# Moving the row scatters of a mixture-of-experts layer between the products of other stages

## The edit

Before, GpSimd scattered rounds 0 and 1 back to back once they were picked, during the shared steps; round 2 two tiles to a weight piece of expert 1; round 3 in one go after those pieces; rounds 4 and 5 one tile to a weight piece of experts 2 and 3, and the other eight tiles in one go after them. Now rounds 0 and 1 go four tiles to a shared step, from step 24 on, each behind a semaphore of that step's products. Rounds 3 to 5 go with the first five pieces of experts 2 to 4, three tiles to a piece and four to the fifth, and the wait for their landing stands behind the fifth piece. The first five pieces of an expert wait for the last up product of the buffer's former expert (`u_done`), the other three for its last down product (`yF_done`). GpSimd's constant tables are made at step 20. The number of rounds that a block's load waits for now counts the non-empty experts ahead of it.

```diff
...
+            dve.scalar_tensor_tensor(out=seen[:, :], in0=nblk[:, :], scalar=0.5, in1=past[:, :], op0=ALU.is_gt,
+                                     op1=ALU.mult).then_inc(tab, 1)
...
+            dve.reduce_sum(by_block[:, 3:4], seen[:, :], AX.X).then_inc(tab, 1)
...
+        SCATTER_AT = COUNT_AT + 2
+        UP_PIECES = 5
...
-                shared(pool, shared_step)
...
+                    if t == ROUTE_AT:
+                        prepare_tables()
+                    if front and t >= SCATTER_AT:
+                        scatter_beside(t)
+                def prepare_tables():
...
-                for k in range(2):
-                    pool.wait_ge(picked, k + 1)
-                    scatter_tiles(k, range(B))
-                    round_landed(k)
+                def scatter_beside(t):
+
+                    k, at = divmod(4 * (t - SCATTER_AT), B)
+                    if at == 0:
+                        pool.wait_ge(picked, k + 1)
+                    pool.wait_ge(yF_done, t - 1)
+                    scatter_tiles(k, (at,))
+                    pool.wait_ge(g_done, t + 1)
+                    scatter_tiles(k, (at + 1,))
+                    pool.wait_ge(hT_lo, t)
+                    scatter_tiles(k, (at + 2,))
+                    pool.wait_ge(hid_done, t + 1)
+                    scatter_tiles(k, (at + 3,))
+                    if t == SCATTER_AT + B // 4:
+                        round_landed(0)
+
+                shared(pool, shared_step)
+                round_landed(1)
...
-                pool.wait_ge(added, NSH)
...
+                def transfers_of(e, c):
+
+                    if e == 1:
+                        return (2 * c, 2 * c + 1)
+                    if e + 1 < TOPK and c < UP_PIECES:
+                        return range(3 * c, 3 * c + (3 if c < UP_PIECES - 1 else 4))
+                    return ()
+
                 for e in range(1, E):
                     if e == 1:
-                        pool.wait_ge(yF_done, NSH)
+                        last = None
+                        pool.wait_ge(u_done, NSH)
                     else:
-                        pool.wait_ge(yF_done, pool.value_load(freed[0:1, e - 2:e - 1], min_val=NSH, max_val=NSH + NBLK))
+                        last = pool.value_load(freed[0:1, e - 2:e - 1], min_val=NSH, max_val=NSH + NBLK)
+                        pool.wait_ge(u_done, last)
                     pool.tensor_tensor(held[:, 14:15], held[:, 0:1], held[:, 1:2], ALU.mult).then_inc(zeroed, 1)
-                    if e == 1:
-                        pool.wait_ge(picked, 4)
-                    elif e + 2 < TOPK:
-                        pool.wait_ge(picked, e + 3)
+                    if e + 1 < TOPK:
+                        pool.wait_ge(picked, e + 2)
                     for c in range(HB):
                         n = (e - 1) * HB + c
                         at = slice(c * PIECE, (c + 1) * PIECE)
+                        if c == UP_PIECES:
+                            if e > 1 and e + 1 < TOPK:
+                                round_landed(e + 1)
+                            if e == 1:
+                                pool.wait_ge(yF_done, NSH)
+                                pool.wait_ge(added, NSH)
+                            else:
+                                pool.wait_ge(yF_done, last)
+                            pool.tensor_tensor(held[:, 15:16], held[:, 0:1], held[:, 1:2], ALU.mult).then_inc(zeroed, 1)
                         pool.wait_ge(ring_in[n % 4], 16 * (n // 4) + 32)
                         pool.tensor_copy(w_hl[0][:, e % 2, at], ring[n % 4]).then_inc(w_hi_pool, 1)
+                        mine = transfers_of(e, c)
+                        scatter_tiles(e + 1, mine[:1])
                         pool.wait_ge(w_hi_pool, n + 1)
                         pool.tensor_tensor(w_hl[1][:, e % 2, at], ring[n % 4],
                                            w_hl[0][:, e % 2, at].bitcast(F32), ALU.subtract).then_inc(w_ready, 1)
-                        if e == 1:
-                            scatter_tiles(2, (2 * c, 2 * c + 1))
-                        elif e + 2 < TOPK:
-                            scatter_tiles(e + 2, (c,))
+                        scatter_tiles(e + 1, mine[1:])
                     if e == 1:
                         round_landed(2)
-                        scatter_tiles(3, range(B))
-                        round_landed(3)
-                    elif e + 2 < TOPK:
-                        scatter_tiles(e + 2, range(HB, B))
-                        round_landed(e + 2)
...
```

More of the change, by code:

```diff
@@ L221, in build @@
         sign = sb("sign", [P, E])
+        seen = sb("seen", [P, E])
         nblk, cumb, base = sb("nblk", [P, E]), sb("cumb", [P, E]), sb("base", [P, E])
@@ L735, in block_columns @@
             dve.reduce_sum(by_block[:, 4:5], past[:, :], AX.X).then_inc(tab, 1)
+            dve.scalar_tensor_tensor(out=seen[:, :], in0=nblk[:, :], scalar=0.5, in1=past[:, :], op0=ALU.is_gt,
+                                     op1=ALU.mult).then_inc(tab, 1)
             dve.tensor_tensor(past[:, :], past[:, :], sign[:, :], ALU.mult).then_inc(tab, 1)
-            dve.wait_ge(tab, 6)
+            dve.wait_ge(tab, 7)
             dve.reduce_sum(by_block[:, 5:6], past[:, :], AX.X).then_inc(tab, 1)
+            dve.reduce_sum(by_block[:, 3:4], seen[:, :], AX.X).then_inc(tab, 1)
             dve.tensor_scalar(by_block[:, 4:5], by_block[:, 4:5], E - 1.0, None, ALU.min).then_inc(tab, 1)
-            dve.wait_ge(tab, 8)
+            dve.wait_ge(tab, 10)
             dve.tensor_scalar(by_block[:, 0:1], by_block[:, 5:6], float(WCOLS), None, ALU.mult).then_inc(tab, 1)
@@ L744, in block_columns @@
             dve.tensor_scalar(by_block[:, 2:3], by_block[:, 4:5], float(D), None, ALU.add).then_inc(tab, 1)
-            dve.tensor_scalar(by_block[:, 3:4], by_block[:, 4:5], 1.0, float(TOPK), ALU.add, ALU.min).then_inc(tab, 1)
+            dve.tensor_scalar(by_block[:, 3:4], by_block[:, 3:4], 1.0, float(TOPK), ALU.add, ALU.min).then_inc(tab, 1)
         def block_rows(pe):
-            pe.wait_ge(tab, 12)
+            pe.wait_ge(tab, 14)
             pe.wait_ge(place, 9)
@@ L1447, in _ @@
-                pool.tensor_copy(row_of[:, :], row_i[:, :]).then_inc(tables, 1)
-                pool.wait_ge(xg_zero, 16 * NZERO)
+                    if t == ROUTE_AT:
[3 more added lines that the diff above has]
+                def prepare_tables():
+                    pool.memset(flat(runT), 1.0).then_inc(zeroed, 1)
+                    pool.memset(ones, 1.0).then_inc(zeroed, 1)
+                    pool.iota(lim_i[:, :], [[P, E]], base=0, channel_multiplier=0).then_inc(zeroed, 1)
+                    pool.iota(row_i[:, :], [[0, 1]], base=0, channel_multiplier=1).then_inc(zeroed, 1)
+                    pool.memset(sign[:, :], 1.0).then_inc(zeroed, 1)
+                    pool.memset(lim_f[:, 0:1], -1.0).then_inc(zeroed, 1)
+                    pool.wait_ge(zeroed, 6)
+                    pool.memset(runT[:, :, 0:1], 0.0).then_inc(tables, 1)
+                    pool.tensor_copy(lim_f[:, 1:E], lim_i[:, 1:E]).then_inc(tables, 1)
+                    pool.affine_select(out=tri, in_=ones, compare_op=ALU.is_ge, fill=0.0, base=-1,
+                                       pattern=[[1, P]], channel_multiplier=-1).then_inc(tables, 1)
+                    pool.memset(sign[:, :].rearrange("p (e two) -> p e two", two=2)[:, :, 1], -1.0).then_inc(tables, 1)
+                    pool.tensor_copy(row_of[:, :], row_i[:, :]).then_inc(tables, 1)
+                    pool.wait_ge(xg_zero, 16 * NZERO)
```

## What the kernel has to compute

```python
shared_out = _silu_and_mul(xf @ shared_w1.T) @ shared_w2.T
logits = xf @ gate_w.T
probs = jax.nn.softmax(logits.astype(jnp.float32), axis=-1)
routing_weights, selected = jax.lax.top_k(probs, TOP_K)
combine = jnp.zeros((T, E), jnp.float32).at[jnp.arange(T)[:, None], selected].add(routing_weights)
gate_up = jnp.einsum('th,eoh->teo', xf, w1)
act = _silu_and_mul(gate_up)
moe_out = jnp.einsum('te,tei,ehi->th', combine, act, w2)
return (moe_out + shared_out).reshape(B, S, Hd)
```

## The kernel as it stood

| what | value |
|---|---|
| median time of 3 runs | 1961.34 us |
| the profiled execution's own time (its span) | 1992.2 us |
| TensorE busy | 1891.5 us, 95% |
| VectorE, ScalarE, GpSimd busy | 51%, 43%, 51% |
| scatters (L1455) | 96, 93.9 us busy on GpSimd |
| gathers onto the residual (L1492) | 80, 124.0 us busy on GpSimd |

### One profiled run, no edit

How to read it: one execution, slowest core, us unless ns; L and a number is a source line. 1 busy time by engine, 2 the same in 40 slices (tenths; PEclk the granted TensorE clock), 3 DMA queues, 4 the chain that set the end, 5 groups by cost and what they waited for, 6 DMA issues and landing times. The chain is left out here.

```text
span 1992.2 us, 39273 instructions
## 1 busy us (share of the span) xinstructions
PE 1891.5 (95%) x11084; PEld 1697.3 (85%) x11085; DVE 1021.5 (51%) x2201; ACT 859.9 (43%) x1880; POOL 1024.6 (51%) x1080
## 2 busy tenths in 40 slices
PE   5999999999999999999889987888999999999997
PEld 4888888888888888888778976778999999999896
DVE  4644444444566566665676454334444444444443
ACT  4654444444566575665564102222333333333332
POOL 5544444442444544444583042776444333488887
PEclk9999999999999999999999989989999999999999
DMA  9777766668678778767362355766555444599999
GB/s 327 237 247 232 230 227 226 228 217 290 243 266 277 260 269 301 262 247 250 118 214 96 96 178 184 249 219 202 139 144 153 129 131 130 146 219 226 204 212 259
DMA packets 235905, 422.49 MB, mean 212 GB/s; under 512 B 41232, under 2 KB 98320, under 8 KB 235792
## 3 DMA queue, kind: packets, MB, share of 16 engines
q1 hardware_dynamic: 119408, 310.79, 47.1%
q10 hardware_dynamic: 95904, 59.15, 10.6%
q0 software_dynamic: 20480, 51.13, 10.3%
HBM read 276.13 MB, written 144.83 MB: 211 GB/s over the span
## 5 line engine op out<-in xcount | busy, mean ns | idle before, releaser
L1133 PE MATMUL bank<-w_hi,xT 128*128 x1776 | 479.2, 332 | 4.7 <-DVE xT L1727 3.4
L994 PE MATMUL bank<-w_hi,xT 128*128 128x512 f32 x1024 | 357.1, 410 | 7.5 <-DMA xT<-xT_att 5.4
L1133 PEld LDWEIGHTS bank<-w_hi,xT 128*128 128x128 f32 x1776 | 318.7, 190 | 12.6 <-issue 7.9
L1399 POOL TENSOR_TENSOR rr<-rr,expo 128x4 f32<-128x4 f32 x128 | 129.0, 1008 | 341.0 <-DVE rr L1623 340.5
L1133 PE MATMUL bank<-w_lo,xT 128*128 x888 | 288.3, 325 | 1.1 <-issue 1.1
L1143 PE MATMUL bank<-w_hi,hT 128*128 x666 | 231.8, 403 | 10.9 <-DVE hT L613 7.5
L994 PEld LDWEIGHTS bank<-w_hi,xT 128*128 128x128 f32 x1024 | 194.9, 190 | 51.5 <-issue 7.8
L1727 DVE TENSOR_TENSOR xT<-bank,xT 128x512 fp32r<-128x512 f32 x111 | 76.8, 692 | 268.7 <-ACT xT L1314 228.3
L1018 PE MATMUL bank<-w_hi,xT 128*128 128x256 f32 x1024 | 208.7, 289 | 0.0
L994 PE MATMUL bank<-w_lo,xT 128*128 128x512 f32 x512 | 204.0, 399 | 0.0
L1041 PE MATMUL bank<-w_hi,oT 128*128 128x512 f32 x512 | 193.3, 418 | 0.0
(11 more groups left out here) (242 smaller groups left out, 4066.1 us busy)
## 6 DMA issues: line engine op xcount, KB each, us to landing
xT<-xT_att SPq DMA_DIRECT2D x126, 512.0 KB, 5.0
w_hi<-w_split SPq DMA_DIRECT2D x64, 512.0 KB, 6.3
w_lo<-w_split SPq DMA_DIRECT2D x64, 512.0 KB, 7.2
rows_flat<-blank SPq DMA_DIRECT2D x111, 264.0 KB, 5.2
raw<-in_weights SPq DMA_DIRECT2D x82, 276.0 KB
w_split<-w_hi SPq DMA_DIRECT2D x64, 276.0 KB, 3.5
w_split<-w_lo SPq DMA_DIRECT2D x64, 276.0 KB, 3.8
xT<-xT_ffn SPq DMA_DIRECT2D x32, 512.0 KB
```

Source lines behind the costliest of these rows:

```text
L994: last = pe.matmul(bank[par][:, :], xT[:, par, a, c * P:(c + 1) * P], w_hl[w][:, fw, c * 512:(c + 1) * 512], start=n == 0, stop=n == 11)
L1133: last = pe.matmul(out_[:, 0:I], xT[:, par, a, c * P:(c + 1) * P], flat(w_hl[w])[:, bass.ds(at + (c * CW + half_ * (I + E)), I)], start=n ...
L1399: pool.tensor_tensor(rr[:, :], rr[:, :], expo[:, :], ALU.pow).then_inc(pw_done, 1)
```

## Measured

The edit saved 0.81% of the run time.

The changed kernel takes 1945.07 us (median of 4 runs, 1943.97 to 1947.13) against 1962.34 us before (1958.82 to 1963.6): a ratio of 0.9919, with an interval of 0.9906 to 0.9933. That is 17 us, where 36 were forecast. Its profiled execution has a span of 1942.2 us, like its timed runs. The trace of before that is shown above had 1992.2 us; all 28 timed runs of that kernel in this study lie between 1955.67 and 1964.65 us. So the first question is what an ordinary execution of it looks like.

What follows compares the result with a forecast made beforehand. The prediction took TensorE to bound the kernel where the change acts. Bursts cost 19.7 + 11.5 + 7.8 = 39 us, a few microseconds would remain, and recovering some 36 us gives 1925 us, range 1902 to 1951 us.

Steps and rivals of the forecast that it cites:

- The losses to the bursts: In the first trace, TensorE loses 39 us in all while GpSimd issues scatters back to back; round 4's burst not counted.
- These three: Rounds 0 and 1 (1174 to 1213 us), round 3 (1280 to 1303), last burst and what follows (1373 to 1400).
- dissolving bursts: Four scatters fit a shared step of about 6.3 us; spacing them recovers some 36 us, a few microseconds of loss remaining.
- The price: Scatters beside weight pieces: about 39 us after an expert's last up product; weights may come a few microseconds late.
- the gathers start when TensorE has passed the experts' blocks: At the kernel's end, gathers wait for TensorE to pass the experts' blocks, so what TensorE gains should reach the end.
- The caveat: The profiled execution is 31 us longer than the timed ones, so its stalls may be exaggerated; the range allows for it.

## Looking back

### Why the prediction was right in direction and wrong in its cause

The time fell as forecast, but by 17.3 us instead of 36, and not for the reason given; that 1945 us lies inside the stated range, 1902 to 1951 us, is luck. The main cause of what was gained is when GpSimd gets to the experts' weights, and not how densely the scatters go: with the order in GpSimd's queue alone changed (rounds 3 to 5 behind the weights of experts 2 to 4), and bursts as dense as ever, the kernel before took 1942.1 us. In an ordinary execution of the kernel before, expert 2's weights stood in GpSimd's queue behind the sixteen scatters of round 3, which kept VectorE waiting for 16.4 us. The change starts on them 25.6 us earlier (1259.8 instead of 1285.4 us), takes 39.4 us over them instead of 25.1, and so is done 11.4 us earlier; VectorE's longest wait for weights falls from 16.4 to 6.3 us, and TensorE passes 53 more matmuls between 1240 and 1450 us, worth 9.2 us. The other part comes from the start by the last up product instead of the last down product, which comes 8.4 us later (a block of 6.3 us and a down product of 2.1): it lets GpSimd begin 8.4 us sooner on expert 12, and from there to its last gather it needs a fixed 249 us (249.1 to 249.9 in eight traces). The two make 17.6 us; the spans differ by 17.8.

- **The losses to the bursts: "These three cost 19.7 + 11.5 + 7.8 = 39 us".** This step failed. The counts were read rightly, but from an execution of 1992.2 us, while every timed run was below 1965. In a second trace of the same kernel, of 1960.0 us, rounds 0 and 1 went back to back through 39 us in which TensorE was busy throughout and passed 225 matmuls (111 in the first trace): 0 us lost instead of 19.7. With only these two rounds back in bursts, the changed kernel took 1943.9 us, no more than with them spaced.
- **That the change gains by dissolving bursts.** Wrong as well. With rounds 3 to 5 in dense bursts of sixteen behind the weights of experts 2 to 4, and nothing else changed, the kernel before took 1942.1 us, and TensorE was busy throughout from 1240 to 1450 us (1201 matmuls instead of 1103). With the scatters spaced as in the change, but the pieces waiting for the down product again, it took 1979.1 us, 1% more than before. The Trainium skill, "DMA: Bandwidth & Descriptors", section "Issuing engines are not separate DMA queues", says that transfers started by different engines run on the same 16 DMA engines and interleave. The trace agrees: from 1174 to 1213 us in the second trace of the kernel before, within the burst of rounds 0 and 1, the queue of GpSimd's scatters took 45.7% of the time of the 16 engines and the queue of SyncE's loads 39.9%. Here that sharing cost TensorE nothing.
- **The price, about 39 us from the last up product to the next expert's last piece, so that weights may come a few microseconds late.** Right: 39.4 us, and TensorE waited 3.1 us for expert 2's and 2.8 us for expert 4's. The price is small only with the earlier start: without it VectorE waited up to 14.8 us for weights, in the kernel of 1979.1 us.
- **That the gathers start when TensorE has passed the experts' blocks, so that its gain reaches the end.** Right in part. The gain did reach the end, but the gathers stand in GpSimd's queue from the pieces of expert 12 on, and the first started at 1719.0 us in the second trace, 230 us before TensorE was done. In that trace, TensorE ended at 1949.3 us and the span at 1960.0; the chain of waits from 1700 us on ran through GpSimd's gathers. The prediction counted the earlier start as a price only; alone, on the kernel before, it brought 1951.9 us with TensorE's stop unchanged. In the changed kernel the chain runs through TensorE, which ends at 1938.9 us of 1942.2: the two are about level.
- **The caveat, that the profiled execution's stalls "may be exaggerated".** It named the fault and did not act on it: taking the 31 us off the 39 would have left 8. The measured 17 us lie between, but they are not what was left of these stalls, as that execution hid the real cause: TensorE was so late in it that GpSimd, done with round 3 at 1302.0 us, still waited for TensorE's last block of expert 0 until 1302.9, and VectorE then waited no longer than 2.7 us for expert 2's weights.

What made that one execution longer stays open. In it several engines stand still together for up to 14 us within bursts, with no releaser that the trace can name, and no later trace, of this kernel or of the six others, shows such a stop. The Trainium skill, "Perfetto Trace Analysis", section "Optimization Strategy", says to find the gaps of the bound engine and what releases each; in the second trace that rule leads straight to the cause: TensorE's longest wait, 13.8 us, names VectorE, and VectorE's, 16.35 us, names GpSimd's `w_lo`. Whether that order and the earlier start give more together than the 1942.1 us of the order alone was not run.

### What to carry to other kernels

Set the span of a trace against the timed runs before any stall is counted; where it is longer by more than the runs differ among themselves, discount the stalls that name no releaser, or look at another execution. On an engine that does two jobs in one queue, ask first which job somebody is waiting for: sixteen scatters in front of a weight split that others waited for cost about 17 us, and bursts of sixteen behind it nothing. And follow the queue of every engine to the end: a start 8 us sooner on an engine that is idle nearly half of the time was worth 7 us by itself, because in that engine's last 249 us it waited for no other engine.

### What the runs showed of the hardware

Dense indirect scatters did not disturb TensorE: with 26 of them in 39 us, mostly 1.27 us apart, with the 16 DMA engines busy for 0.86 of the time and 296 GB/s moved, it passed 225 matmuls in 39 us at full clock. A stop costs more than its length: in the second trace of the kernel before, TensorE waited 13.8 us, and between 1280 and 1342 us it passed 97 matmuls fewer than in a steady stretch, worth 17.0 us. The other 3 us lie right behind the stop (us, busy time and instructions of TensorE, its weight loads, VectorE, ScalarE and GpSimd, TensorE's clock, DMA share, GB/s):

```profile
1312.00:1318.00 6.00, 5.99 (x16) 5.13 (x17) 1.65 (x4) 1.01 (x2) 4.78 (x5) 0.50 0.69 267
1318.00:1342.00 24.00, 24.00 (x138) 22.32 (x138) 12.38 (x24) 7.17 (x15) 18.84 (x22) 1.00 0.74 225
```

For 6 us after the stop the granted clock is 0.50, the lower of its two levels (1.2 GHz), and 16 matmuls pass where a steady stretch has 34; from 1318 us on it is at full clock (2.4 GHz) again.
